# A three-layer interaction tower on eight cores: layer 0 without split products, and a tile's two DMA chains merged by a DMA

### What does this kernel compute?

```python
def _cin_layer(x0, xi, W):                       # per sample b and embedding column d
    Wr = W.reshape(F0_, Fi, Fn)
    return jnp.einsum('bid,bjd,ijn->bnd', x0, xi, Wr)

e = stack([tbl_f[ids[:, f]] for f in range(64)], axis=1)   # 512 x 64 x 16
h = e
for W in (W0, W1, W2):                           # 64*64, 64*128, 64*128 rows, 128 columns
    h = _cin_layer(e, h, W); outs.append(h)
z = sum(concatenate(outs, axis=1), axis=-1)      # 512 x 384
h = concatenate([z, dense_ctx], axis=1)
h = maximum(h @ W_top1 + b_top1, 0)
h = maximum(h @ W_top2 + b_top2, 0)
y = h @ W_top3
```

### What was edited?

Layer 0's products are no longer split: all 85 are one fp32 matmul, and `w0_hi`, `w0_lo`, `z_hi` and `z_lo` go. The room is used for `z` (12 buffers, before 9) and `tmp` (6, before 4). In tiles that have no Q slot (0 to 4) one more accumulating DMA, issued at slot 5 of the next tile, adds chain 0's sum to chain 1's, and VectorE folds in three adds, from slot 8 (before four, from slot 5). Two P slots of tile 5 become Q. The first rows are selected into four PSUM banks and copied half by half, there are 7 warm-up matmuls (9 before), the last tile's `h1_hi` is written by VectorE itself, its folds come a slot earlier, and the loads of `w2` and of the top weights are paced otherwise.

```diff
-WARMUP = 9
+WARMUP = 7
-ZBUFS = 9
-ZHBUFS = 4
-
-SPLIT = [
-    [],
-    [],
-    [16],
-    [9, 10, 11, 12, 13, 14, 15, 16],
-    [0, 2, 3, 6, 7, 8, 9, 10, 11, 12, 13, 14, 15, 16],
-]
+ZBUFS = 12
...
-TMPS = 4
+TMPS = 6
...
-    "FDPDPVPDPDPDPDPD",
+    "FDPDPVPDPDPDQDQD",
     "FDPDPDQDPDQDQDDD",
...
-HEAD = [None, 5, 1, 5, 0]
+HEAD = [None, 4, 1, 5, 0]
...
-XT_AT = [None, 3, 1, 5, 0]
+XT_AT = [None, 3, 0, 5, 0]
...
-FOLD_FROM = [5] * (TILES - 1) + [3]
-H1_SLOT = [10] * (TILES - 1) + [8]
+FOLD_FROM = [8] * (TILES - 2) + [5, 3]
+MERGED = [t for t in range(TILES) if not any(r == "Q" for r in ROLES[t])]
+MERGE_AT = 5
+H1_SLOT = [12] * (TILES - 2) + [10, 8]
...
-W2_SLOT, W2_STEP, W2_LATE = 34, 4, 6
-TOP_SLOT, TOP_STEP = 98, 4
+W2_SLOT, W2_STEP, W2_LATE = 24, 5, 7
+TOP_SLOT, TOP_STEP = 101, 3
...
+            def merge(t):
+
+                pool.wait_ge(act_quad, ACT_INDEX[SECOND[t]] + 1)
+                for chain in range(2):
+                    pool.wait_ge(pool_add[chain], 16 * adds_by(t + 1, chain))
+                nc.gpsimd.dma_start(acc_p[:, t % 2, 1, :], acc_p[:, t % 2, 0, :], accum_op=ALU.add).then_inc(merged, 16)
...
+                if s % QUADS == MERGE_AT and s // QUADS - 1 in MERGED:
+                    merge(s // QUADS - 1)
...
-            act.wait_ge(selected, 3)
-            copy(xa[:, 0, 0:P], xa_out, base_act)
+            for h in range(2):
+                act.wait_ge(selected, 1 + h)
+                copy(xa[:, 0, h * F:(h + 1) * F], xa_first[h], base_act)
...
-                if s == W0_HI_SLOT:
-                    for part in range(len(W0_PARTS)):
-                        act.wait_ge(w0_sum[part], 1)
-                    copy(w0_hi[:], w0[:], w0_hi_ready)
...
             def fold_step(t, step):
                 acc = acc_d[:, t % 2, :]
+                if t in MERGED and step == 0:
+                    dve.wait_ge(acc_half, 2 * accs_by(t + 1))
+                    dve.wait_ge(act_quad, acts_by(t + 1))
+                    dve.wait_ge(merged, 16 * (MERGED.index(t) + 1))
+                    nc.vector.tensor_tensor(acc, acc, acc_p[:, t % 2, 1, :], ALU.add).then_inc(fold, 2)
+                    return
+                step += t in MERGED
...
+                    nc.vector.tensor_tensor(h1_hi[:, t % 2, :], acc[:, 0:N], acc[:, N:2 * N], ALU.add).then_inc(h1_hi_ready, 1)
                     nc.vector.tensor_tensor(h1[:, t % 2, :], acc[:, 0:N], acc[:, N:2 * N], ALU.add).then_inc(fold, 1)
...
-                if n in SPLIT[g]:
-
-                    i = SPLIT_INDEX[g, n]
-                    pe.wait_ge(z_lo_ready, i + 1)
-                    if i == 0:
-                        pe.wait_ge(w0_lo_ready, 1)
-                    hi, lo = z_hi[:, i % ZHBUFS, 0:WIDTH[g]], z_lo[:, i % ZHBUFS, 0:WIDTH[g]]
-                    nc.tensor.matmul(out, w0_hi[:, n, :], hi, start=first, stop=False)
-                    nc.tensor.matmul(out, w0_lo[:, n, :], hi, start=False, stop=False)
-                    nc.tensor.matmul(out, w0_hi[:, n, :], lo, start=False, stop=last).then_inc(z_used, 1)
-                else:
-                    wait_product(pe, g, n)
-                    nc.tensor.matmul(out, w0[:, n, :], z[:, zi % ZBUFS, 0:WIDTH[g]], start=first, stop=last).then_inc(z_used, 1)
+                wait_product(pe, g, n)
+                nc.tensor.matmul(out, w0[:, n, :], z[:, zi % ZBUFS, 0:WIDTH[g]], start=first, stop=last).then_inc(z_used, 1)
```

More of the change, by code:

```diff
@@ L51 @@
 NT0 = BLOCK // 2 + 1
-WARMUP = 9
+WARMUP = 7
 TURN_LEAD = 2
 TURNED = [1, 2, 3, 4, 8, 12, 16]
-ZBUFS = 9
-ZHBUFS = 4
-SPLIT = [
-    [],
-    [],
-    [16],
-    [9, 10, 11, 12, 13, 14, 15, 16],
-    [0, 2, 3, 6, 7, 8, 9, 10, 11, 12, 13, 14, 15, 16],
-]
+ZBUFS = 12
 POOL_PRODUCTS = [[] for _ in GROUPS]
-SPLITS = [(g, n) for g in range(NG) for n in SPLIT[g]]
-SPLIT_INDEX = {gn: e for e, gn in enumerate(SPLITS)}
 Z_INDEX = {}
@@ L117, in spread @@
     return [first + j * (last - first) // (STEPS - 1) for j in range(STEPS)]
-LO_LAG, L0_LAG = 2, 5
+L0_LAG = 5
 STEPS = NT0 + L0_LAG
-HEAD = [None, 5, 1, 5, 0]
+HEAD = [None, 4, 1, 5, 0]
 TAIL = [None, 5, 5, 5, 5]
@@ L131 @@
         POOL_PRODUCTS_AT.setdefault(STEP_SLOT[g][n] - POOL_LEAD, []).append((g, n))
-W0_HI_SLOT, W0_LO_SLOT = 22, 25
 HALVES = 5
 HALVES_SLOT = [None] + [GROUPS[g][0] * QUADS - HALVES for g in range(1, NG)]
-XT_AT = [None, 3, 1, 5, 0]
+XT_AT = [None, 3, 0, 5, 0]
 XT_SLOT = [None] + [GROUPS[g - 1][0] * QUADS + XT_AT[g] for g in range(1, NG)]
-FOLD_FROM = [5] * (TILES - 1) + [3]
-H1_SLOT = [10] * (TILES - 1) + [8]
+FOLD_FROM = [8] * (TILES - 2) + [5, 3]
+MERGED = [t for t in range(TILES) if not any(r == "Q" for r in ROLES[t])]
+MERGE_AT = 5
+H1_SLOT = [12] * (TILES - 2) + [10, 8]
 G_SLOT = [15] * (TILES - 1) + [11]
@@ L240, in tower @@
         w0 = sb("w0", [P, NT0, N])
-        w0_hi = sb("w0_hi", [P, NT0, N], F32R)
-        w0_lo = sb("w0_lo", [P, NT0, N], F32R)
         w1_hi = sb("w1_hi", [P, F * N], F32R)
@@ L247, in tower @@
         z = sb("z", [P, ZBUFS, WIDE])
-        z_hi = sb("z_hi", [P, ZHBUFS, WIDE], F32R)
-        z_lo = sb("z_lo", [P, ZHBUFS, WIDE], F32R)
         h0_hi = sb("h0_hi", [P, 2, WIDE], F32R)
@@ L286, in tower @@
         w0_sum = [sem("w0_sum0"), sem("w0_sum1"), sem("w0_sum2")]
-        w0_hi_ready = sem("w0_hi_ready")
-        w0_lo_ready = sem("w0_lo_ready")
         w1_in = [sem(f"w1_in{c}") for c in range(CHUNKS)]
@@ L303, in tower @@
         z_used = sem("z_used")
-        z_hi_ready = sem("z_hi_ready")
-        z_lo_ready = sem("z_lo_ready")
         h0_whole_ready = sem("h0_whole_ready")
@@ L320, in tower @@
         pool_sum = sem("pool_sum")
+        merged = sem("merged")
         fold = sem("fold")
@@ L354, in tower @@
         xa_out, xb_out = gx[:, 0:P], small[:, 0:P]
+        xa_first, xb_first = [gx[:, 0:F], small[:, 0:F]], [yq[:, 1, 0:F], yq[:, 2, 0:F]]
         select_a, select_b = tmp[:, TMPS - 1, 0:P], tmp[:, TMPS - 1, P:2 * P]
@@ L412, in wait_base @@
             if g == 0:
-                engine.wait_ge(base_act, 1)
-                engine.wait_ge(base_dve, 1)
+                engine.wait_ge(base_act, 2)
+                engine.wait_ge(base_dve, 2)
             elif g == 1:
@@ L518, in pool_sum_quad @@
                 pool.wait_ge(act_quad, ACT_INDEX[k] + 1)
+                pool.wait_ge(pool_add[0], 16 * adds_by(k // QUADS + 1, 0))
                 if SUM_INDEX[k] > 0:
@@ L572, in x_out @@
                 copy(xs_hi[:, tiles, :], xs[:, tiles, :], xs_hi_ready)
-            def z_high(g, n):
-                i = SPLIT_INDEX[g, n]
[L576 to L580, removed]
             def scale(k):
@@ L672, in _ @@
                 for g in range(1, NG):
-                    for j in range(STEPS):
-                        if s == STEP_SLOT[g][j] and j in SPLIT[g]:
-                            z_high(g, j)
                     if s == HALVES_SLOT[g]:
@@ L683, in _ @@
             copy(h2part[:, 0, :], l2_out[0], h2part_ready)
-            h1_high(TILES - 1)
             act.wait_ge(g_ready, TILES)
@@ L731, in product @@
                     turn(g, n + TURN_LEAD)
[L733 to L738, removed]
             def low(g):
@@ L771, in accumulate @@
                     return
-                if k == NARROW - 1:
-                    dve.wait_ge(fold, 4 * t + 1)
+                if NARROW - 2 <= k < NARROW:
+                    dve.wait_ge(fold, 4 * t + 3 - (NARROW - k))
                 if k == FIRST_D[t]:
@@ L827, in fold_last @@
                 if step == 0:
-                    dve.wait_ge(acc_half, 2 * ACC_INDEX[NARROW - 1])
+                    dve.wait_ge(acc_half, 2 * (ACC_INDEX[NARROW - 3] + 1))
                     dve.wait_ge(act_quad, ACT_INDEX[SECOND[t]] + 1)
@@ L833, in fold_last @@
                 elif step == 1:
-                    dve.wait_ge(acc_half, 2 * (ACC_INDEX[NARROW - 1] + 1))
+                    dve.wait_ge(acc_half, 2 * (ACC_INDEX[NARROW - 2] + 1))
                     dve.wait_ge(pool_sum, len(SUM_QUADS))
@@ L839, in fold_last @@
                     dve.wait_ge(fold, 4 * t + 2)
+                    dve.wait_ge(acc_half, 2 * (ACC_INDEX[NARROW - 1] + 1))
                     nc.vector.tensor_tensor(acc[:, 0:2 * N], acc[:, 0:2 * N], acc[:, 2 * N:4 * N], ALU.add).then_inc(fold, 1)
@@ L849, in _ @@
             w0_add(1)
-            dve.wait_ge(selected, 4)
-            nc.vector.tensor_copy(xb[:, 0, 0:P], xb_out).then_inc(base_dve, 1)
+            for h in range(2):
+                dve.wait_ge(selected, 3 + h)
+                nc.vector.tensor_copy(xb[:, 0, h * F:(h + 1) * F], xb_first[h]).then_inc(base_dve, 1)
             for n in range(NT0):
@@ L864, in _ @@
                         w1_low(c)
-                if s == W0_LO_SLOT:
-                    dve.wait_ge(w0_hi_ready, 1)
-                    nc.vector.tensor_tensor(w0_lo[:], w0[:], w0_hi[:].bitcast(F32), ALU.subtract).then_inc(w0_lo_ready, 1)
                 if ROLE[s] == "D":
@@ L872, in _ @@
                         add(k)
```

(15 more changed lines are left out.)

### Where does the old version spend its time?

The page is one execution under the profiler, slowest core; times in us unless marked ns, Lnnn a source line. Parts: engine busy times, 40 slices in busy tenths (PEclk is TensorE's granted clock), DMA queues, the critical chain, the costliest instruction groups (busy, mean ns, idle before and its releaser), DMA issues.

```text
span 186.6 us, 3419 instructions; the slowest of 8 cores (181.9 to 186.6 us)
## 1 busy us (share of the span) xinstructions
PE 167.6 (90%) x986; PEld 122.3 (66%) x986; DVE 141.2 (76%) x453; ACT 113.3 (61%) x384; POOL 99.0 (53%) x110
## 2 busy tenths in 40 slices
PE   6969998997987898899899979999999499999895
PEld 3439554684865676577787855668787277766694
DVE  1139559989899665999999959999973991959602
ACT  2130679979385497646996856769887326970201
POOL 3870488979785288899236131711366453591000
PEclk9996999999999999999999999999999855999999
DMA  5899971883758888885689795782996851300000
GB/s 120 202 270 301 288 208 8 138 152 60 127 95 132 147 150 175 150 173 116 135 139 220 163 192 88 151 165 69 181 188 109 214 124 56 60 4 0 0 4 4
DMA packets 17767, 24.60 MB, mean 132 GB/s; under 512 B 3347, under 2 KB 9812, under 8 KB 17748
## 3 DMA queue, kind: packets, MB, share of 16 engines
q0 software_dynamic: 7216, 11.54, 38.0%
q1 hardware_dynamic: 10532, 12.84, 24.0%
HBM read 12.31 MB, written 0.00 MB: 66 GB/s over the span
## 4 chain that ended last, share of the span: by engine, by line
DMA 28%; PE 25%; issue 14%; DVE 13%; POOL 10%; ACT 7%; SPq 1%; DVEq 0%; POOLq 0%; ACTq 0%
DMA acc_p<-tmp 26%; POOL raw L485 7%; DVE acc_d L788 5%; PE l0bank L956 5%; PE yq L997 5%; PE yq L998 4%; PE yq L999 4%; ACT tmp L605 3%; PE l0bank L1004 3%; DMA ident<-eye_dram 3%; POOL acc_p L512 2%; DVE z L408 2%; DVE acc_d L767 1%; DVE z_lo L737 1%; PE gx L1035 1%
## 5 line engine op out<-in xcount | busy, mean ns | idle before, releaser
L605 ACT ACTIVATE tmp<-yq,xs 128x128 f32<-128x128 f32 x228 | 63.8, 387 | 18.7 <-DMA acc_p<-tmp 15.3
L512 POOL DMA_DIRECT2D acc_p<-tmp x43 | 39.1, 910 | 50.3 <-ACT tmp L605 29.1
L997 PE MATMUL yq<-w_hi,h_hi 128*128 128x512 f32 x117 | 52.8, 452 | 4.9 <-DVE acc_d L788 3.4
L788 DVE SCALAR_TENSOR_TENSOR acc_d<-yq,xs,acc_d 128x128 f32<-128x128 f32 x180 | 49.9, 344 | 6.0 <-PE yq L999 3.7
L998 PE MATMUL yq<-w_lo,h_hi 128*128 128x512 f32 x117 | 47.3, 404 | 0.0
L999 PE MATMUL yq<-w_hi,h_lo 128*128 128x512 f32 x117 | 47.2, 403 | 0.0
L485 POOL DMA_INDIRECT raw<-tables_dram,idx x32 | 35.5, 1109 | 15.2 <-issue 7.2
L997 PEld LDWEIGHTS yq<-w_hi,h_hi 128*128 128x128 f32 x117 | 22.9, 195 | 12.8 <-DVE acc_d L788 5.5
L956 PE MATMUL l0bank<-z,w 128*128 128x128 f32 (+1 forms) x124 | 27.1, 348 | 4.5 <-issue 2.1
L956 PEld LDWEIGHTS l0bank<-z,w 128*128 128x128 f32 x124 | 20.7, 207 | 11.0 <-issue 4.9
L999 PEld LDWEIGHTS yq<-w_hi,h_lo 128*128 128x128 f32 x117 | 22.8, 195 | 5.3
(11 more groups left out here) (122 smaller groups left out, 216.4 us busy)
## 6 DMA issues: line engine op xcount, KB each, us to landing
acc_p<-tmp POOLq DMA_DIRECT2D x43, 256.0 KB
w_sb<-w_dram SPq DMA_DIRECT2D x8, 512.0 KB, 6.3
w_sb<-w_dram SPq DMA_DIRECT2D x16, 256.0 KB
gbuf<-w0b_dram SPq DMA_DIRECT2D x3, 320.0 KB
w<-w0a_dram SPq DMA_DIRECT2D x2, 384.0 KB
w<-wt_dram SPq DMA_DIRECT2D x3, 256.0 KB
raw<-tables_dram,idx POOLq DMA_INDIRECT x32
z<-wt_dram SPq DMA_DIRECT2D x2, 256.0 KB
```

The lines of the kernel that those rows point to most:

```text
L512: nc.gpsimd.dma_start(acc_p[:, t % 2, chain, :], tmp[:, TMP_INDEX[k] % TMPS, :], accum_op=ALU.add).then_inc(pool_add[chain], 16)
L605: ins = nc.scalar.activation(out[:, m * N:(m + 1) * N], yq[:, k % YBANKS, m * N:(m + 1) * N], ACT.Copy, scale=xs[:, t, i:i + 1])
L788: ins = nc.vector.scalar_tensor_tensor(out=acc[:, cols], in0=yq[:, k % YBANKS, cols], scalar=xs[:, t, i:i + 1], in1=acc[:, cols], op0=ALU. ...
L997: nc.tensor.matmul(bank, h0_hi[:, g % 2, lhs], w1_hi[:, rhs], start=True, stop=False)
```

### How fast was the old version?

| what | value |
|---|---|
| median of 3 runs | 189.13 us (188.48 to 189.34) |
| profiled execution | 188.58 us, span 186.6 us on its slowest core, core 1 |
| spans of the eight cores | 181.9 to 186.6 us, mean granted clock 1.000 to 0.963 |
| busy share of the span | TensorE 90%, VectorE 76%, ScalarE 61%, GpSimd 53% |
| granted clock, slices 35 to 37 of 40 | 0.8, 0.5, 0.5 |
| chain that ended last, by engine | DMA 28%, TensorE 25%, issue 14%, VectorE 13%, GpSimd 10%, ScalarE 7% |
| TensorE's longest waits | for the low part of `z` 4.1 us, for VectorE's D slots 3.4 us |
| starts of a split product's three weight loads, timeline | 118.63, 118.74, 118.86 us |
| an unsplit product's two matmuls in the chain of waits, 256 columns | 0.43 us |
| layer 1's output of tiles 2, 4, 6 and 7 turned by TensorE's `gx`/`small` matmuls, first at | 81.70, 117.59, 152.12, 165.12 us |
| splitting the layer 0 weights | 2.0 us ScalarE, 2.4 us VectorE |

### What did the forecast say?

The prediction took VectorE (114 to 130 us) and elsewhere the chains of accumulating DMAs to bound the kernel. It summed 189.1 - 5 - 1 - 0.7 + 1 = 183.4 us and predicted 183.5 us, range 178.5 to 188.3.

### What happened to the run time?

Change in run time: +6.5%.

The changed kernel took 200.75 us (median of 4 runs, 199.10 to 202.15), the kernel before beside it 188.81 us (187.39 to 189.34): 1.0645 times as long, 95% interval 1.0513 to 1.0777. Its profiled execution took 201.66 us, with spans of 193.3 to 199.7 us and a mean granted clock of 0.844 to 0.864 on all eight cores, where before it was 0.963 to 1.000. In some runs pairs of cores are granted 0.81 of the clock for most of the span: medians are over all runs, while a ratio leaves a run out if one of the chip's two dies (cores 0 to 3 and 4 to 7) was slower in it than the other.

The account below looks back on a forecast made before the run.

Parts of the forecast that it names:

- The kernel isn't held by TensorE's arithmetic.: Whole kernel: VectorE is busy for all of 114 to 130 us; elsewhere waits run through the accumulating DMAs.
- Without the splits four tiles get 5 us shorter, though TensorE has 2 us more to do.: Tiles 3 to 6: 17.5 us each fall to 15 or 16, where DMA chains hold them; 5 us gained.
- The later fold and the buffers give 1 us.: Around the folds: part of ScalarE's 15.3 us and VectorE's 8.1 us of waits goes, mostly overlapping; 1 us more.
- Five merging DMAs cost 1 us of queue load.: Accumulating chains: five merging DMAs against two adds moved to GpSimd load a busy queue, 1 us back.
- The strongest way to the other side, 191 us.: Merge at slot 5, fold at slot 8: VectorE stalls 2 us or more in five tiles, clock drops; slower 0.08.
- Four first banks and the direct high part, 0.7 us.: First rows and the end: four first banks and the direct high part give 0.7 us.

### Why was the prediction wrong?

The main cause of the 12 us lost is that the fold of a tile's sums came too late for TensorE, by the merging DMA and by the later slots that make room for it, and TensorE, stopped at it, went on at a lower clock. With both taken out of the changed kernel it took 181.9 us, not 200.75. With the merges alone taken out the median was 196.0 us. The 18.8 us between the two ends hold a third part, a granted clock of 0.81 for most of the span on some pairs of cores, and the slowest core sets the time. Over the cores that kept a mean clock of 0.93 or more the median span was 176.8 us with both taken out, 182.1 us with the merges alone taken out and 190.1 us in the changed kernel (30, 37 and 11 cores), so the late slots cost some 5 us and the merges 8 us without it. (The first two medians come from two chips, on which the kernel before had 184.3 and 184.2 us by this count.) The cores with a mean under 0.87 had 190.5, 193.9 and 195.3 us (2, 10 and 18 cores); most cores of the changed kernel are among them, and few of the kernel with both taken out. On the kernel before, where the comparison is clean, the five merges cost 20.7 us (206.8 against 186.1 us, both with the late fold).

- **"The kernel isn't held by TensorE's arithmetic."** Right of the kernel before, and wrong of what the change makes of it. With layer 0 in fp32 alone TensorE was busy for all of 90 to 138 us at the full clock, on the slowest core. A kernel in that place pays for the stops of TensorE and for a lower clock. Cores at 0.81 had a median span 2.4 us longer than the others on one chip in the kernel before (186.5 against 184.1 us), and 8.4 us longer there with fp32 products and later fold slots (192.3 against 183.9 us).
- **Without the splits four tiles get 5 us shorter, though TensorE has 2 us more to do.** Right in size: taking out the splits alone gave 5.9 us (182.4 against 188.3 us), with 24 us of instructions gone from VectorE and ScalarE. But I had the DMA chains as the new limit of these tiles, and it was TensorE, as above.
- **The later fold and the buffers give 1 us.** This is the step that failed. I counted VectorE's 8.1 us of waits before the folds and took a later slot for relief. I didn't look at who waits for the fold: the tile's low part moved from slot 11 to 13, TensorE asks for it at 15, and with five banks it can be that far ahead of VectorE. TensorE waited for the low part 3.5 to 5.7 us a core with the late fold alone and up to 6.1 us with fp32 products too, against at most 0.6 us before and at most 1.0 us in the changed kernel with the early fold and no merges. On the kernel before, still held by VectorE and the DMAs, the late fold even gained 2.6 us (186.1 against 188.7 us); on top of the fp32 products it took all of their gain away, from a ratio to the kernel before of 0.972 to 1.003, 5.8 us, the second ratio with two runs behind it.
- **Five merging DMAs cost 1 us of queue load.** This term failed too: it was mis-sized, because priced as load and not as latency, and it measured 20.7 us on the kernel before, the largest miss of the sum. In the changed kernel the first merge was issued 3.4 us after VectorE had come to the fold, and each one's fold started 4.5 to 5.4 us after its issue. VectorE waited 14.9 us for five of them, 8.24 us for the first, and TensorE stopped 6.61 us at that one.
- **The strongest way to the other side, 191 us.** It was this mechanism, with a stall of "2 us or more" per merge, where 14.9 us over five is 3.0 us each. What it lacked is the clock's price. After the first stop the clock was 0.50 from 60 to 68 us, and later 0.81 almost to the end. On the six cores that had 0.81 throughout two tiles, these took 18.2 to 18.3 and 19.7 to 19.8 us, by the times at which a tile's last small product starts (108.2, 126.5 and 146.1 us on core 1). With fp32 alone, at the full clock, they took 15.6 to 16.0 and 16.4 us (99.6, 115.5 and 131.9 us on core 5). 15.6 and 16.4 us over 0.81 are 19.3 and 20.2 us, so the clock is enough for that difference. The chance of 0.08 for slower was far too low for a way with so short a margin: 3.3 us of slots for a DMA whose own rows said 3.5 to 5.4 us.
- **Four first banks and the direct high part, 0.7 us.** With the buffers, the Q slots and the paced loads they gave 0.5 us together (181.9 against 182.4 us), or 1.8 us by the ratios, within the noise; they weren't taken apart.

The Trainium skill has the fall to half under "TensorE: Matmul & The Clock Gate", section "What's actually happening": the array's clock is gated at half rate unless TensorE has been busy. The trace agrees: 0.50 follows the stop of 6.61 us, and at 80 us, in the kernel without merges, one of 1.43 us.

What stays open is why the clock of 0.81 comes. The runs were on several chips, and the chip matters. On one, five of six runs of the changed kernel without merges had it, none of four with fp32 alone, none of four with the merges on the kernel before, and one of seven of the kernel before itself. On a second, none of four with the late fold alone had it, one of four of the changed kernel without merges and with the early fold, and one of seven of the kernel before. On a third it came in nine of twelve runs with fp32 products and the late fold on the kernel before, and in four of five of the changed kernel without merges and with four buffers. But there 11 of 13 runs of the kernel before had it too. So it needs no part of the change, and whether a part makes it likelier is shown at most for the first chip. Stops alone didn't draw it there: with the merges on the kernel before TensorE waited most (17 to 18 us a core between 34 and 150 us), without it. Nor did TensorE's busy share, 16.00 of 16 us with fp32 alone.

### What carries over to other kernels?

Before a step is moved later because its own engine waits at it, ask which engine waits for its result, and by how many slots that engine can run ahead: here two slots were the whole margin. Price a DMA put into a chain by its time from issue to landing plus the delay until its engine comes to issue it, not by its bytes. And a change that relieves a second engine makes TensorE's idle time dear: each further stop costs itself and the slow clock after it, and a core at 0.81 of the clock costs 8 us where it cost 2. So parts of a change that each look small are best timed one by one.

### What did the runs show of the hardware?

- TensorE's granted clock had a third value beside 0.50 and 1.00: 0.81, held on a core from its start, at 32 to 98 us, to the end of the span or a few us before it, with drops to 0.50 in between. It came on pairs of cores, 0 and 1, 2 and 3, 4 and 5, 6 and 7, in nearly every run that had it, often on one pair alone: cores 6 and 7 at mean clocks of 0.830 and 0.824 with cores 4 and 5 of the same die at 0.963 and 0.936, in the changed kernel without merges. How often it came with one and the same kernel differed by chip: the kernel before had such pairs (means of 0.83 to 0.86) in 11 of 13 runs on one chip, in one of seven on each of two others. The Trainium skill, "TensorE: Matmul & The Clock Gate", section "Seeing it yourself", tells of a peak-current limiter that takes a whole die to 13/16 (81%) of the clock; the value agrees with these traces, the reach doesn't, and the measurement decides.
- A single fp32 matmul, which the trace shows as two instructions, takes the place of three fp32r matmuls on TensorE at nearly no cost at 256 columns: 0.43 us in the chain against starts 0.11 us apart (from one slot's start to the next it is 1.12 us with the pair and 1.05 us with the three, as medians of the kernel before), and the kernel got 5.9 us faster without the splits.
- An accumulating DMA between two SBUF sums of 256 KB took 4.4 and 4.7 us in the chain of the changed kernel, like one from a `tmp` buffer (3.4 to 5.4 us in the chain of the kernel before).
